# A selective state-space stack on one core: rows loaded by channel, and VectorE's limb parts half a step later

## The chip, the cores and the metric

The kernel runs on one core of a Trainium2 chip. The number that counts is the device time of one execution in microseconds (us). Names of engines as in the profile: PE is the matrix engine, PEld its weight loads, DVE VectorE, ACT ScalarE, POOL GpSimd, SP the engine whose queue issues all transfers.

## The reference

Three layers of a selective state-space model, then a recurrent (GRU) layer and a mixture of experts. Only the three layers matter here; they work on 64 sequences of 750, 375 and 187 steps, 64 channels e, 64 states n:

```python
def _ssm_layer(x, A_log, Dp, W_dbc, W_dt, b_dt):
    A = -jnp.exp(A_log)
    dbc = jnp.einsum('ble,ce->blc', x, W_dbc)
    delta, Bm, Cm = jnp.split(dbc, [DT_RANK, DT_RANK + N_STATE], axis=-1)
    delta = jax.nn.softplus(jnp.einsum('blr,er->ble', delta, W_dt) + b_dt)
    dA = jnp.exp(delta[..., None] * A)
    dBx = (delta * x)[..., None] * Bm[:, :, None, :]
    def combine(c1, c2):
        a1, h1 = c1
        a2, h2 = c2
        return (a1 * a2, h1 * a2 + h2)
    _, hs = jax.lax.associative_scan(combine, (dA, dBx), axis=1)
    y = jnp.einsum('blen,bln->ble', hs, Cm)
    return y + Dp * x
for i in range(NUM_LAYERS):
    x = _ssm_layer(x, A_log[i], D[i], W_dbc[i], W_dt[i], b_dt[i])
    if i < NUM_LAYERS - 1:
        b, l, d = x.shape
        x = x[:, :l // 2 * 2].reshape(b, l // 2, 2, d).mean(axis=2)
```

## The kernel before

**Tiling.** Sequence steps are taken in chunks of five: 150 chunks in layer 0, 75 in layer 1, 38 in layer 2, 263 together. A chunk's states lie in one of three buffers `h`, and each step of a chunk is two half-steps, so a chunk has ten slots s = 0 to 9. In a slot POOL multiplies the state of the step before by the decay (L339) and DVE adds the new input (L396); in odd slots DVE first multiplies the new input by B (L392). POOL's slot s waits for DVE's add of slot s-2.

**The decay.** exp(delta*A) is a product of short numbers: delta and A are each cut into three bf16 parts ("limbs"), and PE multiplies nine pairs of them for 16 channels at a time (`row` holds delta's limbs, `al` those of A). It does so in 24 steps i = 0 to 23 (`delta_broadcast`, L598), each of three or two channels of `row`, into two PSUM buffers by turns; ACT takes the exponential of each step (L508). POOL's slot 0 of the next chunk waits for all 24.

**The limb chain.** Each engine runs one loop of periods; in period p the engines work on several chunks at once. For chunk p+2, PE forms the z and B projections at step 2 (L568, L569). ACT makes softplus' pieces before its exponentials 3 and 4 (L477 to L486). DVE finishes delta and forms delta*x (L418, L420, L421; here called DL), PE turns delta*x by a transpose (L572), ACT writes the first limbs (L496, L497; P0), DVE subtracts them (L425, L426; R1), ACT writes the second limbs (L500, L501; P1), DVE the third (L430, L431; P2). After P2, SP stores the limbs to memory (`limbs_out`: `ud`, `ubd`, `ux`), waits until `ud` has landed, and loads `row` from `ud` in three transfers, one for each limb of delta, all 16 channels in each. PE's step 0 of period p+1 waits for all three.

**What sets the order.** It is written out by hand. Seven constants say where the chain's links stand: `DL_SLOT`, `R1_SLOT` and `P2_SLOT` are the slots after whose add DVE does its parts; `DT_STEP`, `P0_STEP`, `P1_STEP` the steps of PE's and ACT's loops; `DX_STEPS` says before which of the 24 steps PE forms the new input (L538, L541) for slots 1 to 9. Every engine takes its instructions strictly in the written order, so a wait in one holds up all behind it on that engine.

Of the kernel before, what the change touches and what calls it, by code (L numbers as in the profile page):

```python
# [13 lines left out]
COLS = T * PAIRS  # L14
# [8 lines left out]
GROUPS = [(q, (0, 3, 6, 9, 12, 14)[m], (3, 3, 3, 3, 2, 2)[m]) for m in range(6) for q in range(4)]  # L23
STEPS = len(GROUPS)
LIMB9 = range(9)
YG = 4

C_STEP, Z_STEP, TR_STEP = 0, 2, 23
CZ_STEP, ZA_STEP, ZL_STEP, DT_STEP, P0_STEP, P1_STEP = 1, 3, 4, 8, 9, 12
DX_STEPS = (0, 2, 5, 7, 10, 12, 15, 17, 20)  # L30
Y_STEPS = (1, 4, 6, 9, 11, 14, 16, 19)
EV_STEPS = (5, 10, 15, 21)
DL_SLOT, R1_SLOT, P2_SLOT = 2, 4, 5

def layer_of(g):
# [3 lines left out]
def ssm(nc, io):  # L40

    ctx = ExitStack()
    with ctx:
# [6 lines left out]
        def sem(name):  # L50
# [12 lines left out]
        row = [sb(f"row{k}", [128, 16, COLS], BF16) for k in range(2)]  # L63
# [21 lines left out]
        as3 = sb("as3", [HALF, 3, 3, HALF], BF16)  # L85
# [16 lines left out]
        ud = nc.dram_tensor("ud", [2, 3, 128, COLS], BF16, kind="Internal").ap()  # L102
        alz = nc.dram_tensor("alz", [3, 128 * HALF * 128], BF16, kind="Internal").ap()

        S = {n: sem(n) for n in (
            "s_const s_w0 s_w1 s_ea s_at s_as s_az s_ai s_al s_wb s_xq s_ud s_ux s_rdx0 s_rdx1 s_bt s_m s_dt s_q0 s_q1 s_q2 s_ua s_xt0 s_xt1 s_xt2 s_yl s_xp s_tr s_xo s_xs s_xin s_x1s s_zb s_za s_rz s_zl s_dl s_dd s_p0 "
            "s_r1 s_p1 s_p2 s_us s_row0 s_row1 s_um0 s_um1 s_cp s_cz s_db s_exp s_dxb s_u s_h s_c s_ev s_y").split()}
        s_row, s_um = [S["s_row0"], S["s_row1"]], [S["s_um0"], S["s_um1"]]
        s_rdx = [S["s_rdx0"], S["s_rdx1"]]
        s_xt = [S["s_xt0"], S["s_xt1"], S["s_xt2"]]  # L110
        block = ctx.enter_context(nc.Block())
        NCONST = 8 * 16
        ZEROED = 7
        ROWS = 3 * 16
        PRODUCTS = 10 * 16
        Z, B_, C_ = 0, 1, 2

# [44 lines left out]
        def halves(c, c0):  # L162

            return turn[0] * 3 + (c0 // 2 + 1)
# [6 lines left out]
        def _(sp):  # L171
# [9 lines left out]
            def expand_A(l):  # L181
                for c in LIMB9:
                    for b in range(2):
                        at0 = (8 * c + 4 * b) * HALF * 128 + 64 * b
                        dst = alz[l, at0:at0 + 4 * 80 * 128].rearrange("(q r n) -> q r n", q=4, n=128)[:, 0:16, 0:HALF]
                        sp.dma_start(dst, as3[:, l, c % 3, :]).then_inc(S["s_ai"], 16)

            def limbs_of_A(l):
                sp.wait_ge(S["s_ai"], 18 * 16 * (3 if l else 1))
# [40 lines left out]
            def limbs_out(c, c0):  # L230

                k, there = c0 % 2, snap(sp, c * 32 + 32)
                sp.wait_ge(S["s_p2"], c + 1)
                for f in range(2):
                    sp.dma_start(ud[k, :, :, 80 * f:80 * f + 80].rearrange("j n x -> n j x"), d3[:, f, :, :]).then_inc(S["s_ud"], 16)
                sp.dma_start(ubd[k].rearrange("l x n g -> n (l x) g"), d3[:, 3].rearrange("p l (x g) -> p (l x) g", x=4)).then_inc(S["s_us"], 16)
                sp.dma_start(ux[k].rearrange("l n x -> n l x"), d3[:, 2]).then_inc(S["s_ux"], 16)
                sp.wait_ge(S["s_ud"], there)
                for j in range(3):
                    src = ud[k, j].rearrange("(g e) x -> g (e x)", e=16).unsqueeze(0).broadcast_to([3, 8, 16 * COLS])  # L240
                    sp.dma_start(row[k][24 * j:24 * j + 24, :, :], src).then_inc(s_row[k], 16)
                sp.wait_ge(S["s_q2"], c + 1)
                sp.dma_start(uad[k].rearrange("b l x g e -> (x g) (b l) e"), u3[:].rearrange("r b l e -> r (b l) e")).then_inc(S["s_ua"], 16)

# [191 lines left out]
        def _(act):  # L436
# [5 lines left out]
            def period(p, k, ls, p0):  # L442
                c, c0, l2 = p + 2, p0 + 2, ls[3]
# [4 lines left out]
                for i, (q, j, ne) in enumerate(GROUPS):  # L448
# [38 lines left out]
                    if i == P0_STEP and l2 is not None:  # L487

                        act.wait_ge(S["s_dt"], c + 1)
                        if c0 > 0:  # L490
                            act.wait_ge(s_row[(c0 - 1) % 2], halves(c - 1, c0 - 1) * ROWS)
                            act.wait_ge(S["s_us"], c * 16)
                            act.wait_ge(S["s_ud"], c * 32)
                            act.wait_ge(S["s_ux"], c * 16)
                            act.wait_ge(S["s_ua"], c * 16)
                        nc.scalar.activation(d3[:, :, 0, :], limbs, ACT.Copy).then_inc(S["s_p0"], 1)  # L496
                        nc.scalar.activation(u3[:, :, 0, :], dx_limbs, ACT.Copy).then_inc(S["s_q0"], 1)  # L497
# [7 lines left out]
                    if ls[2] is not None:  # L505
                        act.wait_ge(S["s_db"], (p + 1) * STEPS + (i + 1))
                        e0 = 16 * q + j
# [13 lines left out]
        def _(pe):  # L521
# [66 lines left out]

            def delta_broadcast(c, c0, i, l):
                (q, j, ne), k = GROUPS[i], c0 % 2  # L590
                if i == 0:
                    pe.wait_ge(s_row[k], halves(c, c0) * ROWS)
                    if c0 in FIRST:
                        pe.wait_ge(S["s_al"], 16 * (l + 1))
                if c0 > 0 or i >= 2:
                    pe.wait_ge(S["s_exp"], c * STEPS + (i - 1))
                for v in range(ne):
                    last = nc.tensor.matmul(psD[i % 2][:, v * COLS:(v + 1) * COLS], al[:, 16 * q + j + v, :], row[k][:, j + v, :], start=True, stop=True)  # L598
                last.then_inc(S["s_db"], 1)
# [659 lines left out]
```

## Time and profile before

| what | value |
|---|---|
| three timed runs | 8094.93, 8097.52, 8108.56 us; median 8097.52 |
| profiled execution, its own time | 8083.83 us |
| its span, first to last instruction | 8082.0 us |
| PE busy | 6186.8 us (77%) |
| DVE busy | 5841.6 us (72%) |
| ACT busy | 4780.4 us (59%) |
| POOL busy | 6182.6 us (76%) |
| transfers, mean over the span | 50 GB/s |

The three layers take the first 7067 us or so; then POOL has hardly anything to do. Its share in the 40 slices of the page is 8 or 9 tenths in all of the layers' slices, the highest of the five. Shares over a whole span hide waits that repeat in every period, so the periods themselves have to be read: the waits, and a timeline of each engine over one of the 263.

### The profile page before, as it was taken

What the parts mean: (1) busy time and instruction counts of PE and PEld (TensorE: products, weight loads), DVE (VectorE), ACT (ScalarE), POOL (GpSimd) and SP (SyncE); (2) the same over time, 40 slices, a digit from 0 to 9 for tenths busy, and PEclk for the clock granted to TensorE, in tenths of its full rate; (3) what the DMA queues carried; (4) which work ended last, traced back from release to release, by engine and by line L of the source; (5) the groups of instructions that cost most, each with busy time, mean ns of one, the idle gap of its engine ahead of it and who ended that gap; (6) DMA issues with size and microseconds to landing.
All of it is one profiled execution on the core that took longest, in us unless ns stands there. A gap on an engine that the chain in (4) does not pass through costs nothing. (4 is left out here: it accounts for less than half of the span.)

```text
span 8082.0 us, 167874 instructions
## 1 busy us (share of the span) xinstructions
PE 6186.8 (77%) x49521; PEld 3618.1 (45%) x49521; DVE 5841.6 (72%) x7479; ACT 4780.4 (59%) x11257; POOL 6182.6 (76%) x2676
## 2 busy tenths in 40 slices
PE   5777777777777777777777777777777777769979
PEld 3444444444444444444444444444444444436645
DVE  5777777777777777777777777777777777743358
ACT  4666666666666666666666666666666666523322
POOL 5888988888888888888888888888888888800000
PEclk9888888888888888888888888888888888865569
DMA  2222222222222222222222222222232222210000
GB/s 84 50 50 49 51 49 49 50 49 50 49 49 51 49 49 50 50 49 50 62 62 61 61 62 61 61 61 62 61 73 61 61 60 62 47 35 0 0 2 15
DMA packets 1373122, 406.12 MB, mean 50 GB/s; under 512 B 1219954, under 2 KB 1308245, under 8 KB 1371494
## 3 DMA queue, kind: packets, MB, share of 16 engines
q1 hardware_dynamic: 1372261, 395.07, 21.5%
q8 instruction: 488, 8.00, 0.4%
q14 instruction: 373, 3.05, 0.1%
HBM read 273.33 MB, written 121.48 MB: 49 GB/s over the span
## 5 line engine op out<-in xcount | busy, mean ns | idle before, releaser
L339 POOL TENSOR_TENSOR h<-h 128x1024 f32<-128x1024 f32 x2624 | 6129.1, 2370 | 861.4 <-DVE h L396 776.9
L508 ACT ACTIVATE h<-psD 128x480 f32<-128x480 f32 (+1 forms) x6312 | 3491.0, 592 | 2098.7 <-PE psD L598 1978.5
L396 DVE TENSOR_TENSOR h<-h,psX 128x1024 f32<-128x1024 f32 x2630 | 3187.2, 1220 | 1103.4 <-POOL h L339 556.6
L598 PE MATMUL psD<-row,al 128*128 128x160 bf16 x16832 | 2114.1, 250 | 1268.2 <-ACT h L508 678.5
L598 PEld LDWEIGHTS psD<-row,al 128*128 128x128 bf16 x16832 | 1381.4, 105 | 1853.2 <-ACT h L508 1066.9
L610 PE MATMUL psC<-h,cz 128*32 128x320 f32 x16832 | 1714.6, 482 | 5.7 <-DVE h L396 4.0
L392 DVE TENSOR_TENSOR psX<-psX,bt 128x1024 f32<-128x1024 f32 x1315 | 1611.0, 1225 | 24.7 <-PE psX L541 24.4
L541 PE MATMUL psX<-rdx,sel 128*128 128x256 bf16 x5260 | 841.4, 282 | 414.8 <-DVE h L396 305.2
L538 PE MATMUL psX<-ua,ub 128*128 128x256 bf16 x5260 | 957.2, 310 | 8.4 <-DVE h L396 4.2
L538 PEld LDWEIGHTS psX<-ua,ub 128*128 128x128 bf16 x5260 | 594.9, 152 | 710.4 <-issue 479.8
L541 PEld LDWEIGHTS psX<-rdx,sel 128*128 128x128 bf16 x5260 | 409.8, 97 | 1065.7 <-issue 846.9
L812 POOL TENSOR_TENSOR hT<-hx,hT 128x352 f32 (+1 forms) x17 | 15.7, 925 | 652.5 <-ACT hx L1031 652.5
L516 ACT ACTIVATE ysb<-psC 128x320 f32<-128x320 f32 x1052 | 462.8, 440 | 60.8 <-PE psC L610 26.7
L418 DVE TENSOR_TENSOR psS<-psS,rz 128x160 f32<-128x160 f32 x263 | 87.5, 333 | 556.6 <-ACT psS L486 556.6
L610 PEld LDWEIGHTS psC<-h,cz 128*32 128x32 f32 x16832 | 344.4, 112 | 321.3 <-issue 80.3
L882 DVE SCALAR_TENSOR_TENSOR nt<-rt,bank 64x64 f32<-64x64 f32 x187 | 39.8, 213 | 333.6 <-PE bank L1135 333.6
L819 POOL TENSOR_TENSOR hcp<-hT,xnT 128x512 f32 (+1 forms) x12 | 15.2, 1271 | 274.8 <-PE bank L1171 261.7
L557 PE MATMUL psS<-xin,wbd 128*128 128x160 f32 x526 | 214.8, 512 | 0.0
L451 ACT ACTIVATE xin<-xin 128x160 f32<-128x160 f32 x113 | 38.0, 336 | 298.6 <-DVE xin L411 225.9
L568 PE MATMUL psS<-xin,wbd 128*128 128x160 f32 x526 | 186.6, 451 | 24.3 <-DMA xin<-xT_in 24.3
L477 ACT ACTIVATE zt<-psS,bd,wdt 128x160 f32<-128x160 f32 x263 | 127.4, 484 | 115.3 <-PE psS L569 112.4
L1017 ACT ACTIVATE rt<-bank 64x64 f32<-64x64 f32 x187 | 40.7, 218 | 261.2 <-PE bank L1134 261.2
(135 smaller groups left out, 4592.7 us busy)
## 6 DMA issues: line engine op xcount, KB each, us to landing
row<-ud SPq DMA_DIRECT2D x789, 120.0 KB
ub<-ubd SPq DMA_DIRECT2D x526, 90.0 KB
ua<-uad SPq DMA_DIRECT2D x2104, 22.5 KB
ud<-d SPq DMA_DIRECT2D x526, 60.0 KB, 1.9
y<-ysb SPq DMA_DIRECT2D x1315, 16.0 KB, 2.5
yld<-y SPq DMA_DIRECT2D x450, 40.0 KB
ubd<-d SPq DMA_DIRECT2D x263, 60.0 KB, 4.9
ux<-d SPq DMA_DIRECT2D x263, 60.0 KB, 4.6
```

What stands on the lines that cost most here:

```text
L339: nc.gpsimd.tensor_tensor(now, now, before, ALU.mult).then_inc(S["s_u"], 1)
L392: nc.vector.tensor_tensor(spread, spread, b_t, ALU.mult).then_inc(S["s_m"], 1)
L396: nc.vector.tensor_tensor(now, now, new, ALU.add).then_inc(S["s_h"], 1)
L477: nc.scalar.activation(zt[:], z, ACT.Abs, bias=bd[:, l2:l2 + 1], scale=wdt[:, l2:l2 + 1]).then_inc(S["s_za"], 1)
L508: nc.scalar.activation(hb[ke][:, :, :, :, e0:e0 + ne].rearrange("p a t x e -> p (a t x) e"), psD[i % 2][:, 0:ne * COLS].rearrange("p (e c) ...
L516: nc.scalar.activation(ysb[:, g, :], psC[:, 0:T * HALF], ACT.Copy).then_inc(S["s_ev"], 1)
L538: last = nc.tensor.matmul(out, ub[k][:, :, :, g].rearrange("p b n -> p (b n)"), ua[k][:, :, g, :], start=True, stop=True)
L541: last = nc.tensor.matmul(psX[:, s % 2, j // 2, 256 * (j % 2):256 * (j % 2) + 256], sel[:, j, :], one, start=True, stop=True)
L557: nc.tensor.matmul(psS[:, zone], wbd[:, C_ + ls[1] % 2, :], xin[k][:], start=True, stop=True).then_inc(S["s_cp"], 1)
L568: nc.tensor.matmul(psS[:, zone], wbd[:, Z, :], xin[kx][:], start=True, stop=True)
L598: last = nc.tensor.matmul(psD[i % 2][:, v * COLS:(v + 1) * COLS], al[:, 16 * q + j + v, :], row[k][:, j + v, :], start=True, stop=True)
L610: last = nc.tensor.matmul(psC[32 * j:32 * j + 32, 0:T * HALF], czv[:, 4 * g + j, 16 * h:16 * h + 32], hb[k][:, 2 * g + j // 2, :, 2 * (j % ...
```

## The change

Two things are changed together. First, `row` is loaded in three transfers by channel instead of by limb: channels 0 to 2, 3 to 8 and 9 to 15, each with all three limbs and all three copies (72 partitions), each with a semaphore of its own. PE's steps 0, 4 and 12 wait for the first, second and third. The order of the nine limb pairs on the partitions is another one, so A's limbs are laid out to match (`c // 3`). Second, DVE's three parts stand one slot later (after the adds of slots 3, 5 and 6), PE's transpose, P0 and P1 two steps later, and PE forms slot 2's input before step 3 and no more before step 2.

```diff
+ROW_PARTS, ROW_STEPS = ((0, 3), (3, 9), (9, 16)), (0, 4, 12)
-CZ_STEP, ZA_STEP, ZL_STEP, DT_STEP, P0_STEP, P1_STEP = 1, 3, 4, 8, 9, 12
-DX_STEPS = (0, 2, 5, 7, 10, 12, 15, 17, 20)
+CZ_STEP, ZA_STEP, ZL_STEP, DT_STEP, P0_STEP, P1_STEP = 1, 3, 4, 10, 11, 14
+DX_STEPS = (0, 3, 5, 7, 10, 12, 15, 17, 20)
-DL_SLOT, R1_SLOT, P2_SLOT = 2, 4, 5
+DL_SLOT, R1_SLOT, P2_SLOT = 3, 5, 6
...
-                        sp.dma_start(dst, as3[:, l, c % 3, :]).then_inc(S["s_ai"], 16)
+                        sp.dma_start(dst, as3[:, l, c // 3, :]).then_inc(S["s_ai"], 16)
...
-                for j in range(3):
-                    src = ud[k, j].rearrange("(g e) x -> g (e x)", e=16).unsqueeze(0).broadcast_to([3, 8, 16 * COLS])
-                    sp.dma_start(row[k][24 * j:24 * j + 24, :, :], src).then_inc(s_row[k], 16)
+                for r in range(3):
+                    e0, e1 = ROW_PARTS[r]
+                    src = ud[k].rearrange("j (g e) x -> (j g) e x", e=16)[:, e0:e1, :].rearrange("r e x -> r (e x)").unsqueeze(0).broadcast_to([3, 24, (e1 - e0) * COLS])
+                    sp.dma_start(row[k][0:72, e0:e1, :], src).then_inc(s_row[k][r], 16)
...
-                            act.wait_ge(s_row[(c0 - 1) % 2], halves(c - 1, c0 - 1) * ROWS)
+                            for r in range(3):
+                                act.wait_ge(s_row[(c0 - 1) % 2][r], halves(c - 1, c0 - 1) * 16)
...
+                if i in ROW_STEPS:
+                    pe.wait_ge(s_row[k][ROW_STEPS.index(i)], halves(c, c0) * 16)
                 if i == 0:
-                    pe.wait_ge(s_row[k], halves(c, c0) * ROWS)
```

On DVE, slots 2 and 3 of a period stood like this before (L396 the add, L392 the multiplication by B, L418 to L421 DL):

```order
L396 TENSOR_TENSOR h<-h,psX 128x4x256 [waits s_u,s_dxb]
L416 REGISTER_ALU
L418 TENSOR_TENSOR psS<-psS,rz 128x160 [waits s_rz,s_zl]
L420 TENSOR_TENSOR zt<-psS,xin 128x80 [waits s_dl]
L421 TENSOR_TENSOR psS<-psS,xin 128x80
L382 REGISTER_ALU
L392 TENSOR_TENSOR psX<-psX,bt 128x1024 [waits s_dxb]
L394 REGISTER_ALU
L396 TENSOR_TENSOR h<-h,psX 128x4x256 [waits s_u,s_m]
```

Now the same place of DVE reads so (L398 is the add, L394 the multiplication, L420 to L423 DL):

```order
L398 TENSOR_TENSOR h<-h,psX 128x4x256 [waits s_u,s_dxb]
L384 REGISTER_ALU
L394 TENSOR_TENSOR psX<-psX,bt 128x1024 [waits s_dxb]
L396 REGISTER_ALU
L398 TENSOR_TENSOR h<-h,psX 128x4x256 [waits s_u,s_m]
L418 REGISTER_ALU
L420 TENSOR_TENSOR psS<-psS,rz 128x160 [waits s_rz,s_zl]
L422 TENSOR_TENSOR zt<-psS,xin 128x80 [waits s_dl]
L423 TENSOR_TENSOR psS<-psS,xin 128x80
```

DL, which waits for ACT's logarithm (semaphore `s_zl`), has gone from between the adds of slots 2 and 3 to behind both. On PE, steps 0 to 3 of a period stood like this before (L598 the steps, L557 the C projection, L610 the output product, L538 slot 2's input, L568 and L569 the z and B projections):

```order
L598 MATMUL psD<-row,al 128x160 [waits s_exp,s_row1]
L598 MATMUL psD<-row,al 128x160 x2
L557 MATMUL psS<-xin,wbd 128x160 [waits s_q2]
L598 MATMUL psD<-row,al 128x160 [waits s_exp]
L598 MATMUL psD<-row,al 128x160 x2
L610 MATMUL psC<-h,cz 32x320 [waits s_ev,s_cz,s_h]
L610 MATMUL psC<-h,cz 32x320 x3
L538 MATMUL psX<-ua,ub 128x4x64 [waits s_h]
L538 MATMUL psX<-ua,ub 128x4x64 x3
L598 MATMUL psD<-row,al 128x160 [waits s_exp]
L598 MATMUL psD<-row,al 128x160 x2
L568 MATMUL psS<-xin,wbd 128x160 [waits s_xt1,s_q2,s_cz]
```

Now these steps of PE, and step 4 behind them, read so (L602 the steps, L541 slot 2's input, L571 and L572 the projections):

```order
L614 MATMUL psC<-h,cz 32x320 x3
L602 MATMUL psD<-row,al 128x160 [waits s_exp]
L602 MATMUL psD<-row,al 128x160 x2
L571 MATMUL psS<-xin,wbd 128x160 [waits s_xt1,s_q2,s_cz]
L572 MATMUL psS<-xin,wbd 128x160
L541 MATMUL psX<-ua,ub 128x4x64 [waits s_h]
L541 MATMUL psX<-ua,ub 128x4x64 x3
L602 MATMUL psD<-row,al 128x160 [waits s_exp]
L602 MATMUL psD<-row,al 128x160 x2
L602 MATMUL psD<-row,al 128x160 [waits s_exp,s_row11]
L602 MATMUL psD<-row,al 128x160 x2
```

Slot 2's input has gone behind the two projections, and step 4 has a wait of its own for the second transfer (`s_row11`).

## Rows read from the trace of the kernel before

**Rows 1.** POOL's groups in 500 to 4000, 4200 to 5900, 6200 to 7050 us:
```profile
L339 POOL TENSOR_TENSOR h<-h 128x1024 f32<-128x1024 f32 x1326 | 3096.6, 2370 | 403.8 <-DVE h L396 360.6 <-ACT h L508 42.0
...
L339 POOL TENSOR_TENSOR h<-h 128x1024 f32<-128x1024 f32 x638 | 1490.6, 2369 | 213.6 <-DVE h L396 191.5 <-ACT h L508 21.1
...
L339 POOL TENSOR_TENSOR h<-h 128x1024 f32<-128x1024 f32 x318 | 742.9, 2369 | 110.3 <-DVE h L396 100.6 <-ACT h L508 9.6
```

**Rows 2.** the waits of the whole span, longest in total first:
```profile
POOL h L339 <- DVE h L396: 776.9, 363, 7.5
...
PE psD L598 <- DMA row<-ud: 556.9, 248, 24.3
DVE psS L418 <- ACT psS L486: 556.6, 263, 26.4
```

**Rows 3.** timeline of POOL, one period, and layer 2's last chunk: start, length, idle:
```profile
3008.31 11.79 POOL L339 TENSOR_TENSOR h<-h 128x1024 f32<-128x1024 f32 x5 [0.32 <-ACT h L508]
3022.84 11.71 POOL L339 TENSOR_TENSOR h<-h 128x1024 f32<-128x1024 f32 x5 [2.74 <-DVE h L396]
...
7043.54 23.24 POOL L339 TENSOR_TENSOR h<-h 128x1024 f32<-128x1024 f32 x10 [0.24 <-ACT h L508]
```

**Rows 4.** timeline of DVE, end of one period and the next:
```profile
3000.44 0.48 DVE L430 TENSOR_TENSOR d<-psS,d 128x320 bf16<-128x320 f32 x1
...
3016.43 1.22 DVE L396 TENSOR_TENSOR h<-h,psX 128x1024 f32<-128x1024 f32 x1 [2.06 <-PE psX L538]
3019.61 0.33 DVE L418 TENSOR_TENSOR psS<-psS,rz 128x160 f32<-128x160 f32 x1 [1.96 <-ACT psS L486]
...
3021.54 2.35 DVE L396 TENSOR_TENSOR h<-h,psX 128x1024 f32<-128x1024 f32 x2
...
3026.99 0.48 DVE L430 TENSOR_TENSOR d<-psS,d 128x320 bf16<-128x320 f32 x1
```

**Rows 5.** timeline of PE in the same period:
```profile
3012.57 0.58 PE L598 MATMUL psD<-row,al 128*128 128x160 bf16 x3 [2.44 <-DMA row<-ud]
...
3015.32 1.07 PE L538 MATMUL psX<-ua,ub 128*128 128x256 bf16 x4
...
3016.59 0.81 PE L568 MATMUL psS<-xin,wbd 128*128 128x160 f32 x2
...
3031.94 0.63 PE L541 MATMUL psX<-rdx,sel 128*128 128x256 bf16 x4
```

**Rows 6.** timeline of ACT in the same period:
```profile
3019.26 0.32 ACT L486 ACTIVATE psS<-zt 128x160 f32<-128x160 f32 x1
...
3026.01 0.43 ACT L500 ACTIVATE d<-psS 128x320 bf16<-128x320 f32 x1
...
3033.40 1.31 ACT L508 ACTIVATE h<-psD 128x320 f32<-128x320 f32 x3
```

**Rows 7.** timeline of SP's DMA queue, layer 0, then layer 1:
```profile
3000.95 1.36 SPq L235 DMA_DIRECT2D ud<-d  x2
...
5511.25 0.92 SPq L235 DMA_DIRECT2D ud<-d  x2
...
5535.22 0.40 SPq L228 DMA_DIRECT2D x<-xin  x1
5536.83 0.90 SPq L235 DMA_DIRECT2D ud<-d  x2
```

**Rows 8.** stretches: busy time of each engine, granted clock, DMA share, GB/s:
```profile
3007.50:3012.00 4.50, 1.30 (x10) 0.75 (x8) 3.08 (x4) 0.58 (x2) 4.18 (x3) 0.82 0.26 93
3012.57:3017.50 4.93, 4.93 (x27) 3.33 (x28) 2.84 (x3) 2.38 (x5) 4.93 (x3) 0.53 0.13 30
```

**Rows 9.** DMA queues and issues, median us to landing:
```profile
q1 hardware_dynamic: 1372261, 395.07, 21.5%
...
ud<-d SPq DMA_DIRECT2D x526, 60.0 KB, 1.9
...
ubd<-d SPq DMA_DIRECT2D x263, 60.0 KB, 4.9
```

More of the change, by code:

```diff
@@ L106, in ssm @@
             "s_const s_w0 s_w1 s_ea s_at s_as s_az s_ai s_al s_wb s_xq s_ud s_ux s_rdx0 s_rdx1 s_bt s_m s_dt s_q0 s_q1 s_q2 s_ua s_xt0 s_xt1 s_xt2 s_yl s_xp s_tr s_xo s_xs s_xin s_x1s s_zb s_za s_rz s_zl s_dl s_dd s_p0 "
-            "s_r1 s_p1 s_p2 s_us s_row0 s_row1 s_um0 s_um1 s_cp s_cz s_db s_exp s_dxb s_u s_h s_c s_ev s_y").split()}
-        s_row, s_um = [S["s_row0"], S["s_row1"]], [S["s_um0"], S["s_um1"]]
+            "s_r1 s_p1 s_p2 s_us s_row00 s_row01 s_row02 s_row10 s_row11 s_row12 s_um0 s_um1 s_cp s_cz s_db s_exp s_dxb s_u s_h s_c s_ev s_y").split()}
+        s_um = [S["s_um0"], S["s_um1"]]
+        s_row = [[S["s_row00"], S["s_row01"], S["s_row02"]], [S["s_row10"], S["s_row11"], S["s_row12"]]]
         s_rdx = [S["s_rdx0"], S["s_rdx1"]]
@@ L113, in ssm @@
         ZEROED = 7
-        ROWS = 3 * 16
         PRODUCTS = 10 * 16
```

## The prediction

> **What bounds the kernel now.** I read the page's busy shares first, then the waits, then one period engine by engine. POOL's groups come first because POOL is the busiest engine of the three layers. In layer 0 a stretch of 3500 us holds 1326 products, that is 132.6 chunks, one every 26.39 us; the same division gives 26.65 in layer 1 and 26.73 in layer 2 [rows 1]. What POOL needs by itself stands in its last chunk: ten products in 23.24 us when nothing holds it up [rows 3]. So some 3 us of every period are waiting, nearly all for DVE's add, 776.9 us in all [rows 2]. The timeline shows where: five products run through, then POOL stands 2.74 us before the sixth, slot 5 [rows 3].
>
> Follow that wait back. Slot 5 waits for the add of slot 3. On DVE this add stands behind DL, and DL waits 1.96 us for ACT's logarithm (L486) after slot 2's add had itself waited 2.06 us for PE [rows 4]; the waits for the logarithm come to 556.6 us over the span, 263 of them [rows 2]. ACT's logarithm ends at 3019.58 [rows 6], because PE could form the z projection only at 3016.59, and PE had stood 2.44 us until `row` landed, at 3012.57 [rows 5]; that wait too comes to 556.9 us in 248 periods [rows 2]. And `row` is late because it starts from P2 of the period before: P2 at 3000.44, step 0 at 3012.57, 12.13 us [rows 4, 5]. From step 0 to the next P2 it is 3026.99 - 3012.57 = 14.42 us [rows 4, 5]. Both together are 26.55 us, one period. So this is a ring: P2, stores, `row`, step 0, logarithm, DL, add of slot 3, POOL's slot 5, add of slot 5, P2. The waits in it are not separate costs; only a shorter ring, or an order that takes a link out of it, gains time.
>
> **The change part by part.** I count from the start of POOL's slot 0 (3008.31 in the rows) and let each product take 2.33 us.
>
> *DL behind the add of slot 3.* Slot 3 ends at 9.3, its add by 10.7, and slot 5 could start at 11.6. DL is needed no more before slot 5; its 0.7 us (0.33 + two of 0.24, the start of it in [rows 4]) fall into the 1.1 us that DVE has free before slot 4 ends. The logarithm comes 7.0 us after step 0 (3019.58 - 3012.57), so step 0 may be as late as 3.7 before DL waits at all. The price if it does: the add of slot 4 is late and POOL stands at slot 6.
>
> *Slot 2's input behind the projections.* It takes 1.07 us [rows 5], which now comes after z and B instead of before: the logarithm gains up to 1.07, the add of slot 2 loses. The input is then ready 5.1 us after step 0 (3012.57 to 3017.4 at L568's end, and the B projection, which I put at 0.3 more). Slot 2 ends at 7.0, so this costs nothing while step 0 comes by 1.9, and up to a few tenths after that.
>
> *P2 behind the add of slot 6.* Slot 6 ends at 16.3, its add at 17.6: P2 stands at 17.6, while in the rows it stands at 18.68. The later place is earlier on the clock because POOL does not stop at slot 5. P2's two instructions (0.48 us [rows 4], and L431, which I put at 0.2 behind it) now delay the add of slot 7, to 20.7; slot 9 needs it at 20.9. PE's input for slot 9 waits for that add; from it to the start of the next slot 0 the rows have 3034.87 - 3031.94 = 2.9 us [rows 3, 5], which gives 23.65. R1 follows slot 5's add and ends near 16.1, and P1 on ACT waits for it. From P1 to the last exponential's end the rows have 3034.71 - 3026.01 = 8.7 us [rows 6]; two exponentials, some 1.1 us, now stand ahead of P1, so 7.6 remain, and the next slot 0 could start at 23.8. Neither is hidden behind POOL's own 23.4; both lie inside the period that I come to below.
>
> *The rows by channel.* The bytes are the same, 360 KB, but the first part is 3/16 of them. While they are moved the queue runs at 93 GB/s with 0.26 of the engines' time, 4.2 of 16 [rows 8]; at that rate 369 kB take 4.0 us, and the part of it that lands after the first transfer, 13/16, is 3.2 us. More, if other transfers share the 93. Against it stands the number of packets, 72 in a part instead of 24 in a limb. The queue's mean packet takes 21.5% x 16 x 8082 us / 1372261 = 20 ns [rows 9]; 48 more cost 1 us of one engine, 0.25 us on four. Bounds: nothing at all if the transfers land together, 4.0 us if the first part took no time. `ud` lands after 1.9 us with `ubd` behind it in the same queue landing after 4.9 [rows 9], so a transfer does not wait for those behind it; I take 3.5 us. Then step 0 comes 12.13 - 3.5 = 8.6 us after P2. Parts two and three land 1.5 and 3.2 us or so after the first, and steps 4 and 12 come no earlier than 4 and 10 us after step 0, so their waits are hidden.
>
> The Trainium skill bears on that choice ("DMA: Bandwidth & Descriptors", section "Queues, rings and completion order"): each DMA engine takes its descriptors in ring order, and a semaphore's increment lands only after the earlier writes of that engine, not after later ones. By that rule the first part lands by itself, as `ud` does; without it the sum would be that of the first rival. Its section "Why a DMA increments its semaphore by 16 and not by 1" has a transfer spread over as many engines as divide both outermost sizes, here 3 and 24 before and 3 and 72 after, so three engines either way; 4.2 busy ones with y's stores among them agree, and an even spread over 16 would have been 0.8 us better still.
>
> *The ring now.* Step 0 comes at 17.6 + 8.6 = 26.2. From step 0 to the next slot 0 the rows have 3034.87 - 3012.57 = 22.3 us, of which about 0.7 go with slot 2's input no longer ahead of exponential 2, and up to 1.3 more if PE keeps its full clock: it is granted 0.53 in the 4.93 us after the wait for `row` [rows 8]. Two periods are therefore 26.2 + 21.6 = 47.8 us, one 23.9. The other way round, if `row` sets the pace: step 0, slot 2's input 5.1, its add and slot 4 to slot 6, P2 at 15.3, and 8.6 more, 23.9 as well. At the best POOL alone remains, 23.4; at a gain of only 2.9 us in landing it is 24.5. I take 23.95 for layer 0.
>
> *Layers 1 and 2.* SP has more to issue there. From P2 to P2 it has 25.58 us and is free 1.21 of them before the second (5535.62 to 5536.83, [rows 7]), so it needs 24.4 at most. I take 24.3 for both.
>
> *Sum.* 150 x 2.44 + 75 x 2.35 + 38 x 2.43 = 366 + 176 + 92 = 634 us. The profiled execution took 8083.8; 8083.8 - 634 = 7450. The median of the timed runs lies 14 us above it, so 7465. What comes after the layers is not touched.
>
> **The rivals.**
>
> 1. *The transfers land together* (their packets alternate on the engines), and the half-step moves are a loss. P2 then stands at 14.8 to 15.3 after step 0 instead of 14.42, with 12.13 behind it: 0.4 to 0.9 us more in each of 263 periods, 8200 to 8330 us. It decides as soon as the first part lands less than 0.9 us earlier. For it: no row shows the three landings apart. Against: the 1.9 and 4.9 us of `ud` and `ubd`.
>
> 2. *The first part lands only half as early*, since the small packets or the stores still draining cost more than the mean packet says. At 1.7 us the ring is 27.4 - 1.7 = 25.7, about 0.8 us gained: 7890 us.
>
> 3. *A new wait in the middle of the period*: PE's input for slots 5 to 9, or P1 on ACT, stands a microsecond later than I count, since all chains now lie within 0.5 us of each other. The period is then 24.9 or 25, and the time about 7730 us. For it: ACT and PE wait on each other in every step. Against: 23.65 and 23.8 are still under the chosen period.
>
> **How the numbers follow.** My forecast has 0.65, rival 3 0.10, rival 2 0.12, rival 1 0.08, and 0.05 is for a ring that closes again near the old length for a cause that I do not see. The forecast's own range is 7330 (POOL nearly alone: 23.5) to 7600 (24.5). To leave out no more than two in ten, the range reaches over rival 3 and part of rival 2: 7330 to 7880. A measurement of this kernel can tell about 0.2% from no change. Faster 0.89, within it 0.03, slower 0.08.
>
> **What would show it.** In the changed kernel's profile POOL's wait for DVE before slot 5 should be gone and its sum under 200 us; DL should not wait; DVE's wait for PE at slot 2 should fall under 0.5 us; PE's wait for `row` should fall from 2.4 to about 0.5 us; the way from P2 to step 0 should be 8.6 us; the period 23.9. The prediction is wrong if P2 to step 0 stays above 10, or if POOL's slot 0 begins to wait more than 1 us for ACT's last exponential.

## The result, and the profile after

The changed kernel takes 7606.43 us, the median of four runs (7599.37 to 7617.07), beside 8100.91 for the kernel before in its four (8094.93 to 8108.56): a ratio of 0.939, 95% interval 0.9374 to 0.9406. Forecast were 7465, with 7330 to 7880 as the range and 7330 to 7600 as the forecast's own. So the sign held and 7606 lies inside the range, just past the forecast's own part of it; some 150 us of the 634 that the sum promised did not come. The profiled execution took 7600.65 us, 483 less than the one before.

Head lines of the page after (span, busy time, POOL's share and the granted clock in 40 slices):

```profile
span 7598.9 us, 168062 instructions
...
PE 5989.4 (79%) x49521; PEld 3497.8 (46%) x49521; DVE 5828.1 (77%) x7479; ACT 4818.5 (63%) x11257; POOL 6188.0 (81%) x2676
...
POOL 6999999999999999999899999999999999600000
PEclk8999999999999999999999899989999999855569
```

POOL, DVE and ACT are busy within 1% as long as before, PE 197 us less, at a mean granted clock of 0.885 instead of 0.854. POOL is at nine tenths or more in nearly every slice of the layers, where it had eight. Its groups by stretch (500 to 3500, 4000 to 5500, 6000 to 6550 us: busy time, mean, idle time by releaser) answer to [rows 1]:

```profile
L341 POOL TENSOR_TENSOR h<-h 128x1024 f32<-128x1024 f32 x1224 | 2861.4, 2372 | 140.7 <-DVE h L398 80.7 <-ACT h L511 58.3
...
L341 POOL TENSOR_TENSOR h<-h 128x1024 f32<-128x1024 f32 x593 | 1387.0, 2372 | 115.7 <-DVE h L398 80.2 <-ACT h L511 34.1
...
L341 POOL TENSOR_TENSOR h<-h 128x1024 f32<-128x1024 f32 x224 | 523.7, 2371 | 30.5 <-DVE h L398 17.3 <-ACT h L511 12.5
```

Ten products to a chunk: a period is now 3000/122.4 = 24.51 us in layer 0, 25.30 in layer 1, 24.55 in layer 2. Against 26.39, 26.65 and 26.73 that is 282 + 101 + 83 = 466 us over 150, 75 and 38 chunks, which leaves 17 of the 483 to the chunks between the layers.

The waits of the whole span, those that answer to [rows 2] (total, times, longest):

```profile
DVE h L398 <- PE psX L541: 351.8, 144, 11.8
...
POOL h L341 <- DVE h L398: 241.0, 269, 9.9
...
PE psD L602 <- DMA row<-ud: 207.3, 154, 20.5
...
POOL h L341 <- ACT h L511: 130.5, 259, 0.8
...
DVE psS L420 <- ACT psS L488: 38.1, 2, 22.6
```

DL's wait for the logarithm is gone, from 263 times to 2. POOL's wait for DVE fell from 776.9 to 241.0, PE's for `row` from 556.9 to 207.3. The first line is what remains: 144 adds of slot 2 wait for PE's input, 2.4 us each. So something happens in about every other period. POOL's timeline shows which two kinds there are (compare [rows 3]):

```profile
2501.08 23.34 POOL L341 TENSOR_TENSOR h<-h 128x1024 f32<-128x1024 f32 x10 [0.79 <-ACT h L511]
2524.72 9.30 POOL L341 TENSOR_TENSOR h<-h 128x1024 f32<-128x1024 f32 x4 [0.30 <-ACT h L511]
2534.50 2.38 POOL L341 TENSOR_TENSOR h<-h 128x1024 f32<-128x1024 f32 x1 [0.47 <-DVE h L398]
2537.85 11.68 POOL L341 TENSOR_TENSOR h<-h 128x1024 f32<-128x1024 f32 x5 [0.98 <-DVE h L398]
```

One period runs through in 23.64 us (2501.08 to 2524.72); the next stands twice, 1.45 us together, and takes 25.3. Each engine's loop has a body of six periods, and over layer 0 the records of POOL's slot 0 alternate in that way: the second, fourth and sixth period of the body take 23.64 to 23.66 on average, the third and fifth about 25.0, and the first 26.1 (the loop's first turn left out).

Why the third and the fifth are late is read on SP's queue: the same instructions after two P2s, in a long and in the following period, and then one place in layer 2:

```profile
2519.18 0.92 SPq L236 DMA_DIRECT2D ud<-d  x2
...
2524.36 2.16 SPq L243 DMA_DIRECT2D row<-ud  x3
...
2544.30 0.92 SPq L236 DMA_DIRECT2D ud<-d  x2
...
2546.65 2.16 SPq L243 DMA_DIRECT2D row<-ud  x3
...
6314.53 0.44 SPq L261 DMA_DIRECT2D rdx<-ux  x1
6315.21 0.40 SPq L229 DMA_DIRECT2D x<-xq  x1
6315.73 0.92 SPq L236 DMA_DIRECT2D ud<-d  x2
```

`row` is issued as soon as `ud` has landed: 5.18 us after the stores in the first case, 2.35 in the second. What lies between them is in the queues' own lines, for the six microseconds behind either P2 (queue, kind: packets, MB, share; then an issue with its median time to landing):

```profile
q8 instruction: 1, 0.02, 1.5%
...
ud<-d SPq DMA_DIRECT2D x2, 60.0 KB, 3.4
...
ud<-d SPq DMA_DIRECT2D x2, 60.0 KB, 1.9
```

In the late case 16 KB of code are brought in on queue 8, the instruction queue, while the limbs are being stored; in the other no such line stands. Counted over the 144 periods of layer 0's loop: in 69 of them such a transfer begins within two microseconds behind the stores, and `row` is issued 4.67 us behind them; in the other 75 it is 2.36. Step 0 comes 9.69 and 7.98 us after P2. These 69 are the P2s of the second, fourth and sixth period of the body. In the kernel before there are 12 of them: the code came later against the stores, mostly some 4 us behind them, when `ud` had landed.

The first period of the body, behind the loop's jump back, is another matter. PE is idle there before slot 1's input, mostly with no engine and no transfer named as the cause. This is the line for it among the waits, before and after:

```profile
PE psX L541 <- issue: 109.6, 32, 3.8
```

```profile
PE psX L544 <- issue: 111.8, 28, 5.1
```

By the records PE stands there in each of the 37 turns behind a jump, 3.5 us on average before and 4.1 after, and at most 1.5 us at this place in the other five periods of the body. The first turns of layers 1 and 2 are entered without a jump; their first period takes 23.67 and 24.13 us in the changed kernel, against 28.5 to 30.8 and 25.9 to 27.8 behind a jump. The stall was there before, but PE then waited for `row` anyway, and much of it was covered: it made P2 to step 0 12.95 us instead of 11.8 in layer 0, and now makes it 10.5 instead of 8.0 (10.2 in experiment 3, where no code meets the stores ahead of it).

What the lateness does next is seen on PE (slot 9's input of the short period, then step 0 of the two cases) and on DVE (from P2 to the next P2; compare [rows 4, 5]):

```profile
2521.80 0.63 PE L544 MATMUL psX<-rdx,sel 128*128 128x256 bf16 x4 [0.24 <-DVE h L398]
...
2527.82 0.58 PE L602 MATMUL psD<-row,al 128*128 128x160 bf16 x3 [1.25 <-DMA row<-ud]
...
2551.88 0.60 PE L602 MATMUL psD<-row,al 128*128 128x160 bf16 x3
```

```profile
2518.67 0.48 DVE L432 TENSOR_TENSOR d<-psS,d 128x320 bf16<-128x320 f32 x1
...
2533.19 1.22 DVE L398 TENSOR_TENSOR h<-h,psX 128x1024 f32<-128x1024 f32 x1 [2.40 <-PE psX L541]
2535.28 1.23 DVE L394 TENSOR_TENSOR psX<-psX,bt 128x1024 f32<-128x1024 f32 x1 [0.87 <-PE psX L544]
...
2543.79 0.48 DVE L432 TENSOR_TENSOR d<-psS,d 128x320 bf16<-128x320 f32 x1
```

Step 0 stands 9.15 us after P2 in the long period (2518.67 to 2527.82) and 8.09 in the next. In the long one it comes 3.1 us into POOL's period, slot 2's input is late by 2.40, slot 3's by 0.87, and POOL pays at slots 4 and 5.

In layer 2 SP itself is late: P2 ended at 6314.18 (its row starts at 6313.70 and takes 0.48), yet SP was at `rdx`, then at the store of x, and stored `ud` at 6315.73, 1.5 us later. By the records it is late by over 0.5 us in 39 of 66 periods of layer 1 and 25 of 27 of layer 2; before, in none.

### The profile page after: what moved, and what is told of

Same layout as the page of the kernel before. It is cut to its first block and busy times, and to the rows that moved or that the text cites. A ratio compares the mean times of both kernels' runs of the same rounds, so it can differ in the third digit from the quotient of the medians.

```text
span 7598.9 us, 168062 instructions
## 1 busy us (share of the span) xinstructions
PE 5989.4 (79%) x49521; PEld 3497.8 (46%) x49521; DVE 5828.1 (77%) x7479; ACT 4818.5 (63%) x11257; POOL 6188.0 (81%) x2676
## 5 line engine op out<-in xcount | busy, mean ns | idle before, releaser
L341 POOL TENSOR_TENSOR h<-h 128x1024 f32<-128x1024 f32 x2624 | 6134.5, 2372 | 376.7 <-DVE h L398 241.0
L398 DVE TENSOR_TENSOR h<-h,psX 128x1024 f32<-128x1024 f32 x2630 | 3209.1, 1220 | 1051.8 <-POOL h L341 609.5
L602 PE MATMUL psD<-row,al 128*128 128x160 bf16 x16832 | 2103.5, 244 | 901.4 <-ACT h L511 627.0
L602 PEld LDWEIGHTS psD<-row,al 128*128 128x128 bf16 x16832 | 1326.5, 101 | 1644.0 <-ACT h L511 1208.9
L394 DVE TENSOR_TENSOR psX<-psX,bt 128x1024 f32<-128x1024 f32 x1315 | 1612.3, 1226 | 151.7 <-PE psX L544 148.0
L614 PE MATMUL psC<-h,cz 128*32 128x320 f32 x16832 | 1663.9, 469 | 21.4 <-ACT ysb L519 14.5
L544 PE MATMUL psX<-rdx,sel 128*128 128x256 bf16 x5260 | 859.9, 286 | 444.1 <-DVE h L398 331.9
L541 PE MATMUL psX<-ua,ub 128*128 128x256 bf16 x5260 | 878.0, 291 | 41.0 <-DVE h L398 31.0
L541 PEld LDWEIGHTS psX<-ua,ub 128*128 128x128 bf16 x5260 | 597.6, 151 | 487.0 <-issue 264.8
L571 PE MATMUL psS<-xin,wbd 128*128 128x160 f32 x526 | 166.8, 408 | 27.2 <-DMA xin<-xT_in 24.4
L560 PE MATMUL psS<-xin,wbd 128*128 128x160 f32 x526 | 183.1, 444 | 0.5 <-DVE xin L413 0.2
L471 ACT ACTIVATE cz<-psS 64x160 f32<-64x160 f32 x526 | 172.1, 327 | 15.6 <-PE psS L560 3.5
```

Of the source, the lines that this page charges most:

```text
L341: nc.gpsimd.tensor_tensor(now, now, before, ALU.mult).then_inc(S["s_u"], 1)
L394: nc.vector.tensor_tensor(spread, spread, b_t, ALU.mult).then_inc(S["s_m"], 1)
L398: nc.vector.tensor_tensor(now, now, new, ALU.add).then_inc(S["s_h"], 1)
L471: nc.scalar.activation(cz[kc][h, :, 0:3:2, 8 * b:8 * b + T].rearrange("p (x a) h t -> p x a h t", a=2), psS[h, zone].rearrange("p (x t a h ...
L541: last = nc.tensor.matmul(out, ub[k][:, :, :, g].rearrange("p b n -> p (b n)"), ua[k][:, :, g, :], start=True, stop=True)
L544: last = nc.tensor.matmul(psX[:, s % 2, j // 2, 256 * (j % 2):256 * (j % 2) + 256], sel[:, j, :], one, start=True, stop=True)
```

## The experiments

The first four ran on one chip beside the kernel before (8049.19 us there), the next four on another (8040.19), then three (8116.46) and one (8048.77) on the first chip again. Ratios are to the kernel before of the same set. The kernel before itself differs by 0.8% between two sets on one chip, so kernels of one set are compared most closely. Mean periods of a layer are taken from the records of POOL's slot 0.

**1. The split alone.** The three transfers by channel, with all steps and slots as before:

```diff
 CZ_STEP, ZA_STEP, ZL_STEP, DT_STEP, P0_STEP, P1_STEP = 1, 3, 4, 8, 9, 12
 DX_STEPS = (0, 2, 5, 7, 10, 12, 15, 17, 20)
 DL_SLOT, R1_SLOT, P2_SLOT = 2, 4, 5
+ROW_PARTS, ROW_STEPS = ((0, 3), (3, 9), (9, 16)), (0, 4, 12)
```

> The rows by channel alone: every slot and step of the limb chain and of slot 2's input back at its old place. Theory A (the earlier landing of the first part is the whole gain; the moves give P2 away): P2 stands near 15.5 us after slot 0 instead of 17.6, so the first part lands before PE can use it even when it is 2 us late; DL after slot 2's add waits a few tenths for the logarithm; the period of layer 0 is 23.4 to 23.7 in all periods instead of 24.5 on average, the time 7400 to 7500 us. Theory B (the moves are needed, because DL still stands between the adds of slots 2 and 3 and waits for the logarithm): POOL waits 1 us or more at slot 5 in each period, period 24.8 or more, 7650 to 7800 us.

Measured: 7498.82 us, ratio 0.9312 (0.9292 to 0.9332). The split alone gives more than the whole change. POOL's timeline and the waits:

```profile
2441.27 81.52 POOL L341 TENSOR_TENSOR h<-h 128x1024 f32<-128x1024 f32 x35 [0.34 <-ACT h L511]
```

```profile
POOL h L341 <- DVE h L398: 233.5, 141, 6.7
DVE psS L420 <- ACT psS L488: 196.3, 116, 22.4
...
DVE h L398 <- PE psX L541: 89.2, 56, 8.6
```

POOL does 35 products without a gap, three and a half chunks at 23.3 us. With the row early, the logarithm is done 7.1 us into the period and DL at its old place starts at 8.3 (medians of layer 0), so there it had nothing to be moved for. DL does wait in 45 of 144 periods of layer 0, 24 of them in the body's first period, and in 60 of 96 in layers 1 and 2; the time is lower all the same. P2 stands at 15.9 us of the period; PE reaches step 0 only 9.44 us later, while the first part is in memory 7.44 after P2: two microseconds in hand for a late landing. And the stores meet the code in 10 of 144 periods only: the transfer that comes in the second, fourth and sixth period begins some 19 to 20 us after POOL's slot 0 in both kernels, but the stores start at 16.4 here, so `ud` has landed by 18.8, and at 18.1 in the changed kernel. Layers 1 and 2 take 24.94 and 24.97: SP is late behind P2 in 55 of 66 and 27 of 27 periods.

**2. The moves alone.** The new steps and slots, with the three transfers by limb as before.

> The moves alone: rows loaded by limb in three transfers as before, the chain's links and slot 2's input at their new places. Theory A (my rival 1's sum): P2 to step 0 stays 12 us, step 0 to P2 grows from 14.4 to 14.8 to 15.3 us, so 8200 to 8330 us, slower than before. Theory B (the moves take the logarithm out of the ring and gain by themselves): under 8000 us.

Measured in one run only: 8378.49 us, 1.041 of the kernel before. POOL's group, 500 to 3500 us:

```profile
L339 POOL TENSOR_TENSOR h<-h 128x1024 f32<-128x1024 f32 x1085 | 2540.8, 2367 | 463.6 <-DVE h L396 387.3 <-ACT h L508 72.5
```

3000/108.5 = 27.65 us a period. The moves do not open the ring; they lengthen it.

**3. Other code addresses.** The changed kernel with 24 matmuls of no use ahead of PE's loop, which only shift where its code lies:

```diff
+            for _ in range(24):
+                nc.tensor.matmul(psD[0][:, 0:128], sel[:, 0, :], sel[:, 1, :], start=True, stop=True)
             run(pe, period)
```

> The changed kernel with 24 small matrix products that nobody reads put once in front of PE's loop, so that all of PE's later code lies 48 instructions further on; nothing else. Theory A (the late rows of every second period of layer 0 come from code loading: a 16 KB transfer of the instruction queue runs while the limbs are stored, and it always does so at the same places of the unrolled six periods; PE's code is the largest): the loads move by some 3 to 4 us against the limb stores, the slow periods change their place or go away, P2 to step 0 comes to about 8 us in layer 0 and its mean period to 23.7 to 24.0, time 7480 to 7550 us. Theory B (the alternation belongs to the double buffers or to the ring itself, a fast period making the next late): the same pattern and the same time, 7595 to 7620 us.

Measured: 7514.04 us, 0.933 (0.9313 to 0.9347). A code transfer meets the stores in 17 periods of layer 0 instead of 69, the period there falls to 24.10, and the sum of the waits follows:

```profile
POOL h L341 <- DVE h L398: 160.8, 194, 10.5
```

That is the test of the code transfers: nothing that computes was changed, the fifth period fell to 23.65 and the third to 24.2. The first, behind the jump, stayed at 25.8. The split alone, in the same set, is 15 us (0.2%) below this kernel, and the intervals overlap: with its code elsewhere the change loses little by the moves. The split alone was not run with the 24 matmuls.

**4. Less on SP.** `rdx` issued by ACT ahead of P1, and the store of x behind the limbs' stores instead of ahead of them:

```diff
-                if l is not None and l > 0:
-                    store_x(c, c0, l)
                 if l is not None:
                     limbs_out(c, c0)
+                if l is not None and l > 0:
+                    store_x(c, c0, l)
```

> The changed kernel with the load of the turned limbs (rdx) issued by ACT ahead of P1 instead of by SP, and SP's store of x put behind the limb stores. Theory A (in layers 1 and 2 SP comes to the limb stores 0.8 and 1.4 us after P2 because its issues fill the whole period): this lateness goes to nearly nothing, periods of layers 1 and 2 fall by 0.6 to 1.1 us, layer 0 stays; 7510 to 7560 us. Theory B (SP's lateness is a consequence of other waits): layers 1 and 2 stay within 0.2 us, 7590 to 7620 us; slower if ACT's issue costs more than ACT's wait before P1 hides.

Measured: 7663.7 us, 0.9513 (0.9493 to 0.9533), slower than the change. SP's lateness in layer 2 went (2 of 27 periods), and a new wait came:

```profile
ACT xq L456 <- DMA x<-xq: 142.3, 37, 5.9
```

ACT needs the buffer of x free at the head of its next period, 3.8 us in each of 37, and layer 2's period rose to 27.3. That SP bounds the layers was neither proved nor refuted by this.

**5. One wide transfer.** The steps and slots of before, and the row in one transfer, its partitions in another order (`al` laid out to match):

```diff
-                for j in range(3):
-                    src = ud[k, j].rearrange("(g e) x -> g (e x)", e=16).unsqueeze(0).broadcast_to([3, 8, 16 * COLS])
-                    sp.dma_start(row[k][24 * j:24 * j + 24, :, :], src).then_inc(s_row[k], 16)
+                src = ud[k].rearrange("j (g e) x -> (j g) (e x)", e=16).unsqueeze(1).broadcast_to([24, 3, 16 * COLS])
+                sp.dma_start(row[k][0:72, :, :], src).then_inc(s_row[k], 16)
```

 Layer 0 at 23.4 to 23.9 us as in the split alone, layers 1 and 2 at 23.9 to 24.4 instead of 25.0: ratio 0.922 (0.915 to 0.928). Rival 1 (the packets stay on three engines): 72 packets on three engines land as late as before, the period stays 26.4, only SP has more room: ratio 0.99 to 1.0. Rival 2 (SP does not bound layers 1 and 2, the code loads do): as the split alone, 0.931.

Measured: 7435.64 us, 0.9249 (0.9234 to 0.9265), a ratio below that of the split alone, in another set, by more than the intervals. The whole row has landed 7.73 us after P2 in layer 0, from a first packet at 5.83; before, the last packet came at 11.56 behind a first one at 6.74. SP's queue issues it in 0.80 us, where the three took 2.16:

```profile
2526.59 0.91 SPq L235 DMA_DIRECT2D ud<-d  x2
...
2528.93 0.80 SPq L240 DMA_DIRECT2D row<-ud  x1
```

Layer 0 is as in the split alone, 23.91 against 23.89, so there an earlier last part is worth nothing. Layers 1 and 2 fall from 24.94 and 24.97 to 24.34 and 24.45: that gain is the row's and SP's, and both stand on SP's queue. Why twelve engines: the Trainium skill ("DMA: Bandwidth & Descriptors", section "Why a DMA increments its semaphore by 16 and not by 1") has a transfer run on the largest number of engines, up to 16, that divides both outermost sizes, 12 for 24 and 72 and three for 3 and 24. The run agrees in direction: the 72 packets took 1.9 us from the first to the last end, and 4.8 before, which is 2.5 times and not four times less; a packet itself took longer, 310 ns on average instead of 251.

**6. The wide transfer, with `rdx` issued by ACT.**

> The one wide transfer, and the load of the products' rows issued by ScalarE ahead of P1 instead of by SP: one issue (0.7 us) and one wait less on SP in each period. If SP still bounds layers 1 and 2 with the wide transfer: ratio 0.004 to 0.006 below that of the wide transfer alone. If SP has room by then: the same within 0.002, or worse by what ScalarE loses at the issue, 0.1 us or so a period at most, 0.004.

Measured: 7431.09 us, 0.924 (0.9224 to 0.9255): the same as the wide transfer alone. SP's lateness in layer 1 fell from 40 to 16 of 66 periods and the period stayed at 24.34. So with the wide transfer SP's lateness no longer sets layer 1's period, unless ACT's issue cost just what it gave; the two are not separated.

**7. The changed kernel again**, beside these.

> The changed kernel once more, on this chip, beside the others. Theory (the moved steps cost, the split gains): 0.937 to 0.941, above the split alone (0.931) by more than the intervals. Rival (the split alone was lower only because of the chip that it ran on): 0.929 to 0.933 here.

Measured: 7564.48 us, 0.9406 (0.9387 to 0.9424). The ratio is 0.9 points above that of the split alone, by more than the intervals, though the two did not run in one set. The traces bear it out: the short periods of layer 0 take 23.64 us here too, where the split's shortest take 23.33, and a code transfer meets the stores in 70 periods.

**8. The wide transfer, with all the moves.**

> The one wide transfer, and P2, R1, DL, P0, P1 and DT at the changed kernel's steps and slots. Theory (with the rows early the moves add nothing, since the logarithm is done before DL anyway, and P2 at 17.6 instead of 15.9 us leaves a late row less time to be made good): 0.005 to 0.012 above the wide transfer at the old places, so about 0.930. Rival (the moves spare POOL the wait behind DL and are worth their delay): equal to the wide transfer at the old places or below it.

Measured: 7593.82 us, 0.9437 (0.942 to 0.9454), 158 us above the wide transfer at the old places on the same chip. Their waits, first with the moves, then without:

```profile
DVE h L395 <- PE psX L537: 323.6, 126, 9.3
...
PE psD L597 <- DMA row<-ud: 250.6, 210, 20.7
...
POOL h L338 <- DVE h L395: 240.6, 256, 7.5
```

```profile
POOL h L338 <- DVE h L395: 175.4, 125, 4.9
...
DVE psS L417 <- ACT psS L485: 159.1, 102, 23.2
...
DVE h L395 <- PE psX L537: 49.9, 41, 6.1
...
PE psD L597 <- DMA row<-ud: 47.7, 29, 21.2
```

With the moves P2 stands at 18.6 us of the period on average instead of 16.4. The row lands 8.39 us after P2 instead of 7.73 (layer 0): 7.5 where no code transfer meets the stores, 9.2 where one does, and with the moves that is in 72 of 144 periods, without them in 7. So PE waits for the row 210 times instead of 29, and slot 2's add behind it. How much of the 158 us is the later P2 by itself and how much the code is not separated here.

**9. The wide transfer with the 24 matmuls.**

> The one wide transfer at the old steps and slots, with 24 matmuls of no use ahead of TensorE's loop over the periods, so that its code lies elsewhere in memory. Nothing else changes. In the wide transfer's trace one period in six (the third of the loop's body) takes 25.9 us in layer 0 and 26.9 in layer 1, behind a first step that comes 11.7 us after P2 where the others have 9.4; the others take 23.3 to 23.7. Theory (that period's lateness comes from where TensorE's code is loaded, not from its data): it falls to 23.4 to 24.2, 1.7 to 2.5 us in 40 periods, 70 to 100 us, ratio 0.912 to 0.918. Rival (its lateness is in its own waits for data): it stays, ratio 0.923 to 0.927.

Measured: 7468.79 us, 0.9198 (0.9182 to 0.9215). In layer 0 nothing moved: the long period still takes 25.99 us. The theory missed. The expectation miscounts that period: it is the first of the loop's body, behind the jump back, and it stays long in the other variants too (26.1 in the changed kernel, 25.8 in experiment 3). In the wide transfer's trace PE stands ahead of it with no engine and no transfer named:

```profile
1700.50 0.99 PE L540 MATMUL psX<-rdx,sel 128*128 128x256 bf16 x4 [3.79 <-issue]
```

A 16 KB code transfer lies inside those 3.79 us (from 1697.32, 1.54 us long). That the jump brings the stall is shown by the turns without one (above); that PE waits for its own code there is likely, and not shown. The ratio is lower than in set two, on another chip; no run compares the two kernels on one.

**10. The slots alone moved, 11. the steps alone moved**, both with the wide transfer.

> The one wide transfer, with only VectorE's DL, R1 and P2 one half-step later (slots 3, 5, 6); DT, P0 and P1 stay at steps 8, 9 and 12. R1 then ends near 16.5 us of the period and P1, which needs it, stands on ScalarE ahead of the exponentials from step 12 on, due at 14.2: ScalarE waits some 2 us in each period, and the later half-steps' exponentials with it. Theory (VectorE's and ScalarE's parts must move together): slower than both moved together, period 25 or more, ratio 0.945 to 0.965. Rival (the cost of the moves is in ScalarE's later P0 and P1, not in VectorE's): 0.925 to 0.935.

> The one wide transfer, with only DT, P0 and P1 (and one input) two steps later; DL, R1 and P2 stay at slots 2, 4 and 5. R1, due at 12.9 us, then waits on VectorE for P0's end near 13.7 plus the copy, and P2 for P1: P2 some 1 us later than 15.9, the adds of slots 5 and 6 with it. Theory (what costs is how late P2 comes and what stands behind it): between the wide transfer at the old places (0.925) and with all moved (0.944), 0.928 to 0.940. Rival (the cost is all in VectorE's slots): 0.923 to 0.927.

Measured: 8111.23 us, 0.9998 (0.9988 to 1.0007) for the slots, 7611.22 us, 0.9376 (0.9361 to 0.9392) for the steps. The waits of the stretch 500 to 3400 us with the slots moved, then those of the span with the steps moved:

```profile
POOL h L338 <- ACT h L507: 204.0, 108, 2.6
...
ACT d L499 <- DVE psS L425: 169.9, 109, 1.6
PEld psS L571 <- DVE psS L420: 169.3, 109, 1.8
```

```profile
POOL h L338 <- DVE h L395: 391.3, 406, 5.5
...
DVE psS L424 <- ACT u L496: 324.2, 263, 4.5
```

With the slots alone ACT stands at P1 until R1 is done and PE at the transpose until DL is done, 1.55 us each in 109 periods, and the exponentials queue behind: the whole gain of the early row is gone, more than was expected (0.945 to 0.965). With the steps alone R1 waits 1.2 us for P0 in every period, P2 comes at 17.6, and the time is about that of all the moves (0.9437 in another set). Either way P2 comes later.

**12. Slot 2's input back at its old step**, all else as changed.

```diff
-DX_STEPS = (0, 3, 5, 7, 10, 12, 15, 17, 20)
+DX_STEPS = (0, 2, 5, 7, 10, 12, 15, 17, 20)
```

> The changed kernel with slot 2's input back at step 2, ahead of the projections; all else as changed. In the changed kernel's slow periods of layer 0 DVE's add of slot 2 waits 2.4 us for this input, and POOL then stands 1.45 us in two places; in all 351.8 us of such waits, 144 times. Theory (a late row is not made good because this input stands behind the projections): the input comes 0.7 to 1.1 us earlier, the wait falls to 1.3 to 1.7 us, a slow period to 24.3 to 25, and the time by 40 to 100 us: ratio 0.927 to 0.935. Rival (the logarithm, one microsecond later then, holds up DL and takes the gain back): 0.938 to 0.943, DL waiting in the slow periods.

Measured: 7612.53 us, 0.9462 (0.9445 to 0.9478), in a set of its own: no gain over the changed kernel's 0.939 and 0.9406.

```profile
DVE psX L394 <- PE psX L544: 323.2, 281, 2.5
...
POOL h L341 <- DVE h L398: 260.1, 249, 8.2
...
DVE h L398 <- PE psX L541: 121.9, 67, 10.1
```

Slot 2's wait fell as expected, 351.8 to 121.9. But it went neither into time nor to DL, as both sides had it: it moved to slot 3's input, where DVE's multiplication by B now waits 323.2 us; the page of the changed kernel has 148.0 for that. Behind a late row another input in PE's order is late instead.

## Why the prediction was right, and where it missed

**The ring: right.** P2, stores, `row`, step 0 did set the period; shortening that link by itself took 6.9% off (experiment 1). Rival 1, transfers that land together, fell: by the packets' records the three parts have landed 8.0, 10.0 and 12.2 us after P2 in layer 0, and PE's steps 4 and 12 never wait.

**The first part 3.5 us earlier: right in size, in part by luck.** It has landed 8.03 us after P2, and the three limbs had landed at 11.56: 3.53. But 8.03 is the mean of two cases, 7.3 us where the stores are left alone and 8.6 to 8.9 where a code transfer meets them. And the sum priced the small packets at the queue's mean of 20 ns, where these take 75 ns and more; the whole row lands later than before. P2 to step 0 was put at 8.6; the mean is 8.80, made of 7.98 and 9.69.

**DL behind slot 3's add: right that it costs nothing there, wrong in what was left unasked.** It waits no more. But with an early row it does not wait in most of layer 0's periods at the old place either, and the split alone is faster all the same, so over the whole span the move bought nothing. (In layer 2 alone the change is the faster, 24.55 us against 24.97; what does that was not followed.)

**P2 at 17.6 and the path over slot 9, 23.65: right for half the periods,** 23.64 to 23.66 in layer 0, and by the links that were named. In the short period shown P2 starts 17.59 us after slot 0, slot 7's add ends at 20.66, slot 9's input starts at 20.72 (2521.80) and the next slot 0 2.92 us later. The step that failed is its balance, "two periods are therefore 47.8 us, one 23.9". It took a mean landing as if each period had it. Two periods of six are late by the code transfers and some 1.35 us longer than the short ones, which puts 0.45 us on the mean; one is late by the jump and 2.5 us longer, 0.41 on the mean. The short ones cannot give that back, since P2's new place holds them at 23.65. (From step 0 to the next slot 0 the sum had 21.6 us; it is 21.9 on average in layer 0, and was 22.25. The up to 1.3 us more that it left open for a full clock did not come.) So layer 0 is 24.51 and not 23.95, 84 us. At the old places POOL's own 23.3 is the floor and the row has time in hand.

**What the sum did not ask: what else happens at P2's new place.** With an early row, P2's old place is 15.9 us after slot 0 and the new one 17.6. That put the limbs' stores where the code is loaded, in 69 periods of 144 instead of 10. Layer 0's period is 24.51 us with the moves, 24.10 with the moves and the code shifted (experiment 3), and 23.89 in the split alone. So about two thirds of the moves' price there goes with the code, as far as three kernels in two sets can show it.

**Slot 2's input, "up to a few tenths": mis-sized.** In the long periods DVE waits 2.4 us and POOL 1.45. Experiment 12 shows that its place is not what costs the time. In the short periods of layer 0, where the row is early, this input is never waited for.

**Layers 1 and 2 at 24.3: the term was too small,** 25.30 and 24.55, another 75 and 10 us. In layer 1 most of it is the jump again, which the sum leaves out: over the eleven turns the first period takes 29.16 us on average and the other five 24.49, which makes 0.78 us of the mean. (It was 27.68 and 26.54 before, and is 27.25 with the wide transfer.) For the rest, 24.4 was read as all that SP needs in a period, from a period in which nothing pressed it. As soon as P2 comes sooner, the stores of the limbs queue behind `rdx` and the store of x. Experiment 5 cut SP's row issues by 1.4 us and took 0.5 to 0.6 us off both layers; how much of that is the issue and how much the earlier landing is not separated.

The three misses come to 169 us, and 151 of the 634 are lacking; the 17 from the chunks between the layers, which the sum had not counted, make up the difference. Of the signs named beforehand, POOL's wait for DVE (under 200 us asked, 241.0 found), slot 2's wait (under 0.5 us asked, 2.4 found) and PE's wait for `row` (about 0.5 us asked, 1.35 found in each of 154 periods) showed the miss. Rival 3, a new wait in the middle of the period at 24.9 to 25 us, describes the long periods; it was held to be a matter of all periods or none.

The sum credited the change as a whole. Its two halves have opposite signs: the split is worth about 6.9%. The moves cost about 0.9 points on top of it (across sets), 1.9 points on top of the wide transfer, and 4.1% alone (one run).

## What to carry to other kernels

Where a ring through memory sets the period, shorten the transfer first and test that alone before moving other links: links that were late only because of it need no move, and a later last link spends the slack that a late transfer needs. Before a transfer is moved to another place of the period, see what else is moved there in every turn; here it was code. Price a period by its variation, not by its mean, when the following one runs on a bound and cannot give time back. And look how a transfer spreads: one whose outermost sizes share 12 (experiment 5, the best kernel here with experiment 6) did the work of three in less time, with two issues fewer.

## What the runs showed of the hardware

Code loads are not free for others. Where a 16 KB transfer of the instruction queue began within two microseconds behind the limbs' stores, `row` could be issued 4.67 us behind them instead of 2.36 (changed kernel, layer 0, 69 and 75 periods). It comes at the same places of an unrolled loop again and again, and 24 idle instructions ahead of the loop cut such meetings from 69 to 17.

A loop's jump back is not free either. PE stood 3.1 to 5.1 us in each of the 37 turns of the changed kernel that are entered by one, and 3.0 to 4.1 in the kernel before, where the wait for `row` hid much of it; the 24 instructions left the stall at 3.4 to 4.5.

The mean granted clock stood higher where PE waited less for the row: 0.854 before (556.9 us of such waits), 0.885 after (207.3), 0.908 with the wide transfer (47.7).
